# Separate work orders for the first pair, the loop and the last pair of an attention and routing stage, with expert weights parted during the last router

**Trace summary.** The page is one execution under the profiler, slowest core; times in us unless marked ns, Lnnn a source line. Parts: engine busy times, 40 slices in busy tenths (PEclk is TensorE's granted clock), DMA queues, the critical chain, the costliest instruction groups (busy, mean ns, idle before and its releaser), DMA issues.

```text
span 2039.5 us, 42655 instructions
## 1 busy us (share of the span) xinstructions
PE 1774.3 (87%) x13746; PEld 1492.4 (73%) x13747; DVE 1075.6 (53%) x2925; ACT 710.7 (35%) x1401; POOL 748.5 (37%) x1021
## 2 busy tenths in 40 slices
PE   5798998989989899898998989986079999999997
PEld 3687777777777777787776877775068888888886
DVE  2455555655556555555555656564344444444443
ACT  1232323322323232332322323232245555554553
POOL 3133233342433433333333343342324444444344
PEclk9898999999999999999998999998589999999999
DMA  3310111111110111110111011110544444444443
GB/s 100 67 24 29 27 27 42 24 32 27 27 44 19 35 27 27 47 22 29 27 27 46 17 35 27 27 34 24 191 92 72 71 68 72 70 72 72 70 72 42
DMA packets 172669, 96.99 MB, mean 48 GB/s; under 512 B 103201, under 2 KB 165793, under 8 KB 172641
## 3 DMA queue, kind: packets, MB, share of 16 engines
q1 hardware_dynamic: 144896, 58.52, 11.7%
q0 software_dynamic: 27744, 38.10, 11.1%
HBM read 44.77 MB, written 46.76 MB: 45 GB/s over the span
## 4 chain that ended last, share of the span: by engine, by line
PE 64%; issue 14%; POOL 7%; DVE 5%; ACT 5%; another core or an unknown queue 2%; DMA 2%; SPq 0%; DVEq 0%; POOLq 0%; ACTq 0%
PE bank L1121 27%; PE scores L1121 11%; PE bank L1177 4%; POOL sorted_rows L744 3%; PE bank L1304 3%; PE scores L1304 3%; PE scores L1364 2%; ACT turned_x L807 2%; PE bank L1364 2%; PE scores L1284 2%; PE scores L1253 2%; PE scores L1347 2%; POOL rstd L682 1%; PE scores L1259 1%
## 5 line engine op out<-in xcount | busy, mean ns | idle before, releaser
L769 POOL DMA_INDIRECT out<-y,ids x144 | 224.7, 1560 | 356.8 <-DMA out<-y,ids 195.8
L984 DVE TENSOR_REDUCE mx<-scores 128x16 f32<-128x1232 f32 x128 | 184.4, 1441 | 223.6 <-PE scores L1232 173.3
L682 POOL TENSOR_TENSOR rstd<-var,half_power 128x2 f32<-128x2 f32 x96 | 67.6, 704 | 541.6 <-DVE var L938 536.6
L1105 DVE SCALAR_TENSOR_TENSOR h<-scores,relu 128x512 f32<-128x512 f32 x144 | 99.6, 692 | 293.2 <-ACT relu L864 242.9
L1121 PE MATMUL bank<-w,turned_x 128*128 128x256 f32 x768 | 216.1, 430 | 38.2 <-ACT turned_x L807 38.1
L1121 PEld LDWEIGHTS bank<-w,turned_x 128*128 128x128 f32 x768 | 154.6, 212 | 74.8 <-ACT turned_x L807 47.4
L807 ACT ACTIVATE turned_x<-bank 128x512 f32<-128x512 f32 x160 | 95.3, 595 | 324.1 <-PE bank L1177 324.1
L744 POOL DMA_INDIRECT sorted_rows<-routed,place x128 | 126.7, 990 | 153.4 <-ACT routed L847 96.5
L1121 PE MATMUL bank<-down_hi,ht_hi 128*128 x576 | 174.7, 303 | 0.1
L1121 PE MATMUL bank<-down_lo,ht_hi 128*128 x576 | 162.2, 282 | 0.0
L1121 PE MATMUL bank<-down_hi,ht_lo 128*128 x576 | 161.9, 281 | 0.0
(11 more groups left out here) (207 smaller groups left out, 4056.6 us busy)
## 6 DMA issues: line engine op xcount, KB each, us to landing
xe<-sorted_rows SPq DMA_DIRECT2D x72, 257.0 KB
x_new<-x_rows SPq DMA_DIRECT2D x32, 256.0 KB, 2.9
out<-x_end SPq DMA_DIRECT2D x32, 256.0 KB, 2.2
raw<-w_up_t SPq DMA_DIRECT2D x8, 512.0 KB, 4.6
raw<-w_down_t SPq DMA_DIRECT2D x8, 512.0 KB, 4.5
ctx<-ctx_t SPq DMA_DIRECT2D x32, 77.0 KB, 2.5
vb<-v_rows SPq DMA_DIRECT2D x64, 38.5 KB
out<-y,ids POOLq DMA_INDIRECT x144
```

Of the source, the lines that this page charges most:

```text
L682: pool.tensor_tensor(rstd[u][:], var[u][:], half_power[:], ALU.pow).then_inc(sem(f"rstd_ready{u}"), 1)
L769: pool.indirect_dma_start(out=acc, out_offset=bass.IndirectOffsetOnAxis(ap=ids[j][:], axis=0), in_=y[j][:], in_offset=None, compute_op=ALU ...
L984: dve.tensor_reduce(mx[u][:, g, :, 0:2 * NC], sc[:, 0:NJ, 0:NC * PK].rearrange("p j (h s) -> p j h s", s=S), AX.X, ALU.max).then_inc(sem(f ...
L1105: dve.scalar_tensor_tensor(out=h[j % 2][:], in0=sc[:, 2 + j % 2, :], scalar=0.0, in1=relu[j % 2][:], op0=ALU.max, op1=ALU.mult)\
```

**Old kernel.**

| | before |
|---|---|
| time, median of 3 (lowest to highest) | 2030.24 us (2026.55 to 2033.9) |
| time of the profiled execution | 2041.33 us |
| its span | 2039.5 us |
| its mean granted TensorE clock, share of full speed | 0.951 |
| TensorE matmul busy | 1774.3 us, 87% of the span |
| VectorE busy | 1075.6 us, 53% |
| ScalarE busy | 710.7 us, 35% |
| GpSimd busy | 748.5 us, 37% |

**Computes.**

```python
x = x + tanh(g_xattn[0]) * L0_xattn(layernorm(x), ctx)     # 16 heads of 16, 77 keys
x = x + tanh(g_ffn[0])   * L0_ffn(layernorm(x))            # real(ifft(fft(x) @ w)) + bias
x = x + tanh(g_xattn[1]) * L1_xattn(layernorm(x), ctx)     # with a relative position bias
x = x + tanh(g_ffn[1])   * L1_ffn(layernorm(x))            # 8 experts, 256 -> 512 -> 256, top 2 of sigmoid scores
```

```python
scores = sigmoid(xf @ gate_w.T)
_, sel = top_k(scores + expert_bias, 2)
for e in experts:
    w_t = sum(where(sel == e, top_scores, 0.0))
    out += square(relu((xf * w_t) @ w_up[e].T)) @ w_down[e].T
```

**Change tried.**

- `first_pass`, `one_pass` and `last_pass` are three lists with orders of their own. The stages are the same in the main, but finer: `queries_hi`, `queries_lo` and `sums` take one head group at a time, `send` and `weigh` one of the two choices, and `choose` and `places` are cut in two.
- The products that put the position bias into the scores are stages of their own, `query_bias` and `key_bias`, ahead of `by_query` and `by_key`. `by_query` and `by_key` no longer clear the scores for the second layer.
- The zero rows go by 9 plain transfers of SyncE (`close`, one for each expert, its row read into a register; one more at the start). The 18 indirect ones are gone.
- The tiles of part 1 are laid out anew, so that six `raw` buffers and the parted weights use memory that falls free earlier. The loading and the parting are stages of `last_pass`; the table of tiles (`tile_rows`) too.

The loop's body, cut:

```diff
+            run("sums", t, 1, 0, 1, 1)
             run("turn", t, "t2", 0)
+            run("query_bias", t, 0, 0)
             run("queries", t, 0, 1)
             run("by_query", t, 0, 1, 0)
             run("turn", t, "a0", 1)
+            run("query_bias", t, 0, 1)
             run("by_query", t, 0, 1, 1)
             run("rows_by", t, 0, 1)
             run("turn_max", t, 0, 1)
+            run("key_bias", t, 0)
+            run("by_key_rest", t, 0, 1)
+            run("turn", t, "t1", 1)
             run("by_key", t, 0, 1)
             run("less_max", t, 0, 1)
-            run("turn", t, "t1", 1)
...
+            run("turn", n, "a0", 0)
...
+            run("gate", t, 1)
...
+            run("rows_by", n, 0, 0)
```

The stages that are moved or new in the last pass:

```diff
+            def load_raw(n):
+                name, k = (("w_up_t", NK), ("w_down_t", NH))[n % 2]
+                sp.dma_start(raw[n % RAWS][:].rearrange("p (k n) -> p k n", k=k),
+                             a[name][n // 2].rearrange("(k p) n -> p k n", p=P)).then_inc(sem(f"raw_in{n % RAWS}"), 16)
+            def raw_early(t):
...
+                for n in range(RAWS):
+                    load_raw(n)
+            def raw_late(t, n):
+                sp.wait_ge(sem("part_hi"), n - RAWS + 1)
+                sp.wait_ge(sem("part_lo"), n - RAWS + 1)
+                load_raw(n)
+            def close(t, e):
+                sp.wait_ge(sem("ends_ready"), 1)
+                carrier(sp)
+                row = sp.value_load(ends[0:1, e:e + 1], min_val=0, max_val=IDLE)
+                sp.dma_start(sorted_rows[bass.ds(row, ROWS), :].rearrange("(b p) d -> p b d", p=P), zero_rows[:]).then_inc(sem("ended"), 16)
-            pool.wait_ge(sem("ends_ready"), 1)
-            pool.wait_ge(sem("zero_ready"), 2)
-            for e in range(NB * (E + 1)):
-                pool.indirect_dma_start(out=sorted_rows, out_offset=bass.IndirectOffsetOnAxis(ap=ends[:, e:e + 1], axis=0),
-                                        in_=zero_rows[:, e // (E + 1), :], in_offset=None).then_inc(sem("ended"), 16)
+            def part_hi(t, n):
+                if n == 0:
+                    for u in range(2):
+                        act.wait_ge(sem(f"pv_done{u}"), 2 * NC * PAIRS)
+                act.wait_ge(sem(f"raw_in{n % RAWS}"), 16 * (n // RAWS + 1))
+                act.activation((up_hi, down_hi)[n % 2][:, n // 2], raw[n % RAWS][:], ACT.Copy).then_inc(sem("part_hi"), 1)
```

The end of `last_pass`, cut; VectorE's stages there are `places`, `part_lo` and `tile_rows`:

```diff
+            run("row_ends", t)
+            run("places", t, 1)
...
+            run("part_lo", t, 7)
...
+            run("part_lo", t, 12)
+            run("store_x", t, 1)
+            run("raw_late", t, 15)
+            run("tile_rows", t)
+            run("part_lo", t, 13)
+            run("close", t, 5)
+            run("close", t, 6)
+            run("close", t, 7)
+            run("part_lo", t, 14)
+            run("part_lo", t, 15)
```

More of the change, by code:

```diff
@@ L117, in build @@
         tile_table = sbuf(keep, "tile_table", [1, 2 * NT], I32)
-        sb1 = lambda name, shape, dt=F32: sbuf(part1, name, shape, dt)
+        zero_rows = sbuf(keep, "zero_rows", [P, NB, ROW])
+        place = [sbuf(keep, f"place{u}", [P, 2, NC], U32) for u in range(2)]
+        routed = [sbuf(keep, f"routed{u}", [P, 2, NC, ROW]) for u in range(2)]
+        ends = sbuf(keep, "ends", [P, E], I32)
+        count = sbuf(keep, "count", [P, E])
+        count_i = sbuf(keep, "count_i", [P, E], I32)
@@ L234, in build @@
         part1.close()
[L235 to L243, removed]
+        loading = ExitStack()
+        raw = [sbuf(loading, f"raw{i}", [P, 1024]) for i in range(RAWS)]
+        loading.close()
         relu = [sb2(f"relu{i}", [P, HID]) for i in range(2)]
@@ L276, in counts, with first_pass @@
             return {name: (signal, t[1] - step, per, more) for name, (signal, t, per, more) in held.items()}
-        def one_pass(run, t, n, first):
+        def first_pass(run, n):
+            run("keys_hi", n, 0)
+            run("keys", n, 0)
+            run("values", n, 0)
+            run("turn_start", n, 0)
+            run("queries", n, 0, 0)
+            run("stats", n, 0, 0)
+            run("norm_start", n, 0)
+            run("keys", n, 1)
+            run("by_query", n, 0, 0, 0)
+            run("keys_lo", n, 0)
+            run("values", n, 1)
+            run("by_query", n, 0, 0, 1)
+            run("turn_max", n, 0, 0)
+            run("by_key", n, 0, 0)
+            run("less_max", n, 0, 0)
+            run("value_rows", n, 0)
+            run("stats", n, 0, 1)
+            run("turn_start", n, 1)
+            run("by_key_rest", n, 0, 0)
+            run("queries", n, 1, 0)
+            run("sums", n, 0, 0, 0, 0)
+            run("by_query", n, 1, 0, 0)
+            run("rstd", n, 0, 0)
+            run("spread", n, 0, 0)
+            run("sums", n, 0, 0, 0, 1)
+            run("queries_lo", n, 0, 0, 0)
+            run("queries_lo", n, 0, 0, 1)
+            run("by_query", n, 1, 0, 1)
+            run("sums", n, 0, 0, 1, 0)
+            run("sums", n, 0, 0, 1, 1)
+            run("turned_start", n, 0)
+            run("turn", n, "a0", 0)
+            run("rows_by", n, 0, 0)
+            run("turn_max", n, 1, 0)
+            run("by_key_rest", n, 1, 0)
+            run("by_key", n, 1, 0)
+            run("maxima", n, 0, 0, 0)
+            run("spread_rest", n, 0, 0)
+            run("spread", n, 0, 1)
+            run("rstd", n, 0, 1)
+            run("maxima", n, 0, 0, 1)
+            run("bias_x", n, 0, 0)
+            run("spread_rest", n, 0, 1)
+            run("bias_x", n, 0, 1)
+            run("spread", n, 1, 0)
+            run("spread", n, 1, 1)
+            run("rstd", n, 1, 0)
+            run("bias_x", n, 1, 0)
+            run("norm_start", n, 1)
+            run("keys_lo", n, 1)
+            run("value_rows", n, 1)
+            run("spread_rest", n, 1, 1)
+            run("rstd", n, 2, 0)
+            run("spread_rest", n, 1, 0)
+            run("rstd", n, 1, 1)
+            run("turn", n, "t1", 0)
+            run("less_max", n, 1, 0)
+            run("rows_by", n, 1, 0)
+            run("sums", n, 1, 0, 0, 0)
+            run("sums", n, 1, 0, 0, 1)
+            run("sums", n, 1, 0, 1, 0)
+            run("queries_hi", n, 0, 0, 0)
+            run("queries_hi", n, 0, 0, 1)
+            run("queries_lo", n, 1, 0, 0)
+            run("maxima", n, 1, 0, 0)
+            run("queries_lo", n, 1, 0, 1)
+            run("divide", n, 0, 0, 0)
+            run("maxima", n, 1, 0, 1)
+            run("divide", n, 0, 0, 1)
+            run("add_x", n, 0, 0)
+            run("stats", n, 1, 0)
+            run("norm", n, 1, 0)
+            run("add_x", n, 1, 0)
+            run("keys_hi", n, 1)
+            run("max_turned", n, 0, 0)
+            run("turned_start", n, 1)
+            run("exp", n, 0, 0, 0)
+            run("stats", n, 2, 0)
+            run("exp", n, 0, 0, 1)
+            run("queries_hi", n, 1, 0, 0)
+            run("queries_hi", n, 1, 0, 1)
+            run("exp_rest", n, 0, 0)
+            run("turned", n, "a0", 0)
+            run("max_turned", n, 1, 0)
+            run("turned", n, "t1", 0)
+            run("exp", n, 1, 0, 0)
+            run("exp", n, 1, 0, 1)
+            run("exp_rest", n, 1, 0)
+            run("norm", n, 2, 0)
+            run("divide", n, 1, 0, 0)
+            run("bias", n)
+            run("turned", n, "t2", 0)
+            run("queries_hi", n, 0, 1, 0)
+            run("divide", n, 1, 0, 1)
+            run("load_x", n, 0)
+            run("loads", n)
+            run("load_x", n, 1)
+            run("values_out", n, 0)
+            run("tables", n)
@@ L306, in one_pass @@
             run("keys_hi", n, 0)
-            run("exp_rest", t, 0, 1)
             run("turned", t, "t2", 1)
-            run("queries", t, 1, 1)
-            run("turn", t, "a1", 0)
-            run("by_query", t, 1, 1, 0)
+            run("queries_hi", t, 1, 1, 0)
             run("maxima", t, 0, 1, 1)
@@ L344, in one_pass @@
[L344 to L347, removed]
[L348 to L349 removed]
+            run("by_query", n, 0, 0, 0)
+            run("sums", t, 1, 1, 0, 0)
+            run("sums", t, 1, 1, 0, 1)
+            run("by_query", n, 0, 0, 1)
+            run("turn", t, "t3", 0)
+            run("sums", t, 1, 1, 1, 0)
+            run("sums", t, 1, 1, 1, 1)
+            run("gate", t, 0)
@@ L358, in one_pass @@
-            run("by_key", n, 0, 0)
-            run("less_max", n, 0, 0)
+            run("sums", n, 0, 0, 0, 0)
+            run("queries", n, 1, 0)
+            run("sums", n, 0, 0, 0, 1)
+            run("by_query", n, 1, 0, 0)
+            run("sums", n, 0, 0, 1, 0)
+            run("sums", n, 0, 0, 1, 1)
+            run("turn", t, "t3", 1)
+            run("by_query", n, 1, 0, 1)
+            run("bias_x", t, 1, 1)
+            run("rstd", t, 2, 1)
+            run("rstd", n, 0, 0)
+            run("bias_x", n, 0, 0)
@@ L370, in one_pass @@
             run("spread", n, 1, 1)
-            run("send", t, 0)
+            run("spread_rest", n, 1, 1)
```

(216 more changed lines are left out.)

465 lines of the change are left out of this document (232 added, 233 removed).

**Outcome.** Change in run time: -5.3%.

| | before | after |
|---|---|---|
| time, median of 8 (lowest to highest) | 2032.07 us (2023.6 to 2037.09) | 1925.37 us (1920.52 to 1927.45) |
| ratio to before, 95% interval | | 0.9473 (0.9453 to 0.9493) |
| span of the profiled execution | 2039.5 us | 1928.6 us |
| mean granted TensorE clock | 0.951 | 0.965 |

A forecast was written before the change was run, and what follows sets the result against it. TensorE was taken to set the time nearly everywhere, with one large hole between the parts. Hole 35, loop 30 and first pair 5 us sum to 70 us off 2030, so 1960 us; range 1925 to 1996 us.

The forecast's parts named there:

- the hole between the two parts: Between the parts, TensorE's 65.6 us standstill falls to 30 us by dropping indirect transfers and loading weights early: 35 us saved.
- the loop: In 15 rounds, work put between turn and use removes most waits for turned activations: 2 us a round, 30 us.
- the first pair: Ahead of the loop, the first pair has holes of its own; its new order was given 5 us.
- TensorE's waits for VectorE's maxima of the scores: In the loop, these waits (11.4 and 6.3 us) mostly stay, since turn and maximum keep their places.
- The waits for the rounded queries: In the loop, the wait for the rounded queries stays for one sequence of two.
- zero-row transfers: In the hole, 18 indirect transfers of zero rows, 22.8 us with gaps, are taken off GpSimd.
- What is left in the hole: Last placing and sending, VectorE's nine low parts from the eighth on (11 us), and the table of tiles: 30 us.
- The way to the other side: In the loop, VectorE or ScalarE late for TensorE by 3 us a round, 45 us: 2040 us; chance of slower 0.04.

The follow-up runs named there:

- both with one more move: Old loop order in the changed kernel, with gaps behind turns filled, GpSimd's four transfers moved, and second sequence's turn t3 put behind the sums: 2005.14 us, ratio 0.9874.

**Why the prediction was wrong.**

The prediction said 1960 us, 70 us less: 35 us from the hole between the two parts (TensorE stands still there), 30 us from the loop and 5 us from the first pair. Its range was 1925 to 1996 us, the upper end being the hole's gain alone (2030 less 35 is 1995). Measured: 1925.4 us, 106.7 us less, at the range's lower end. The direction and the places were right, and one term was mis-sized by far: the loop.

- **The loop, 2 us a round forecast, 5.45 us measured (30 against 82 us).** This is the step that failed, and the loop's new order is the main cause of the outcome. With the old order put back into the loop alone the kernel took 2045.6 us, 120 us over the changed one; no other part of the change carries as much. The term counted TensorE's waits for activations that it has transposed and ScalarE copies back (turned), and that count was good: over 14 rounds they fell from 41.7 to 10.1 us, 2.3 us a round. It left out what follows in the next two points.
- **TensorE's waits for VectorE's maxima of the scores were to stay.** They fell from 37.6 to 10.0 us over 14 rounds, 2.0 us a round, of which 1.0 us came back as a wait ahead of the products of the position bias for which no event is named. The waits for the rounded queries halved, as forecast, which is 0.5 us a round that the sum didn't count. All idle time of TensorE fell from 8.8 to 5.2 us a round.
- **The clock had no term at all.** TensorE ran 6.6 us of each round at 1.2 GHz before and 3.4 us after, on average; half of that is time, 1.6 us a round or some 24 us in all. The prediction's row of a loop stretch had shown a granted clock of 0.98, and a mean over 285 us hides that the loss sits in two places of a round: the clock fell at the first in 13 of 14 rounds before and in 5 of 14 after, at the second in 5 and in 4.
- **The clock doesn't follow the idle time, and no part of the order stands for the whole.** With the products of the position bias put back behind their waits, in the new order, the kernel took 1982.3 us: 57 us lost, with 2.3 us more idle time and 4.6 us more at the low clock a round. Put ahead in the kernel before and nothing else changed, they gave nothing (2037.3 against 2031.5 us): 0.8 us less idle a round, 2.4 us more at the low clock. From the kernel with the old order put back (2045.6 us), putting work into four gaps between a turn and its use gave 38 us, moving four of GpSimd's transfers gave 36 us, and both with one more move 40 us. The loop's gain is thus shown for the order together with the bias products ahead; a sum of single moves doesn't give it, and why the new order loses the clock in fewer rounds stays open.
- **The hole, 35 us forecast, 29 us measured.** What fills it before was read rightly. What the change takes out of it was not, and that the size came near is in part luck. Starting the loads and the parting of the weights early was to take some 20 of their 31 us out of the hole, beside the 22.8 us of zero-row transfers. With loads and parting put back behind the last router the hole grew by 7.8 us only and the kernel took 1929.75 us, 4.4 us more, as the early parting also makes the last router end 6.7 us later. What is left in the hole was put at 30 us and is 36.6 us, since the table of tiles and then the load of the first routed rows stand at its end, and one weight load in between took 10.8 us.
- **The first pair, 5 us forecast.** It isn't seen. Marked by the router's rank product, which runs once for each sequence, the stretch ahead of 14 rounds of the loop and the one from them to the end of the last pair are together 4.0 us shorter, and they hold the fifteenth round, which alone gives 5.45 us.
- **The way to the other side** was that the new order makes VectorE or ScalarE late for TensorE by 3 us a round. It didn't come. The old list in the new layout did take 3.0 us a round more than in the kernel before, but only 0.8 us of it was idle time; the rest was the clock (12.7 against 6.6 us at the low level).

**What to carry to other kernels.**

Where TensorE leads a loop, read a round as products at full clock, idle time, and half of the time at the low clock, and look for the low clock in stretches of a few microseconds and in many rounds; a mean over rounds hides it, and a single round can mislead (one kernel kept the clock in 9 rounds and lost it in 5 at the same stages). A move that removes idle time can be paid back at the low clock (0.8 us less idle and 2.4 us more at the low clock made no gain), and the gains of single moves don't add up, so an order is to be timed as a whole. Work moved into an earlier stage gives only what that stage doesn't lose by it: 7.8 us of the hole were worth at most 4.4 us of time.

**What the runs showed of the hardware that was not expected.**

- In 14 of 14 rounds before, VectorE's maxima waited 3.5 us (4.9 us with the old list in the new layout) while GpSimd issued four indirect transfers. VectorE started 0.02 us after TensorE's signal for the scores; that signal came 2.5 us (3.9 us) after the recorded end of the last score product, where it is 0.03 us elsewhere. With these transfers moved on GpSimd's list alone no such signal was late in any round. What delays it is open: in the kernel before, the signals for other scores came on time beside other such transfers of the same round.
- The gap alone doesn't set the clock. The changed kernel runs the same stages with the same two waits of TensorE (0.6 us, in the first round 0.9, and 1.09 us) in each of 14 rounds; the clock fell there in 5 and stayed in 9. From one such place to the next it took 82.6 to 82.7 us where the clock fell here and once more later in the round, and 78.2 to 78.3 us where it didn't fall. With the bias products behind their waits the same stages and waits came with a fall in 12 of 14 rounds. In the loop before, no wait of TensorE was longer than 1.7 us, and the clock still fell in 13 of 14 rounds. What decides a single round is not shown.
